# Cross attentions of a two-layer decoder: exponentials per head on ScalarE, straight from the score banks

### What is the reference?

```python
def xattn(x, context, Wq, Wk, Wv, Wo, bo):          # h heads of d = 64
    q = (x @ Wq).reshape(B, Sq, h, d).transpose(0, 2, 1, 3)
    k = (context @ Wk).reshape(B, -1, h, d).transpose(0, 2, 1, 3)
    v = (context @ Wv).reshape(B, -1, h, d).transpose(0, 2, 1, 3)
    scores = jnp.einsum('bhid,bhjd->bhij', q, k) * d ** -0.5
    attn = jax.nn.softmax(scores, axis=-1)          # over 77 keys
    out = jnp.einsum('bhij,bhjd->bhid', attn, v)
    return out.transpose(0, 2, 1, 3).reshape(B, Sq, h * d) @ Wo + bo
```

### What does the change do?

For the cross attentions of both layers VectorE takes a minimum of scores that are folded negated, so the minimum is the maximum with its sign turned; ScalarE then takes the exponential of each head from the PSUM bank, with scale -1 and that limit as bias, writes it to SBUF and collects the head's sum. The subtraction, the one exponential of the tile and VectorE's sum are gone. The bank is now emptied by ScalarE.

```diff
+EXP_BY_HEAD = (0,1,)
@@ emptied_by
+    if step[0] == "x_score":
+        return "scalar" if step[1] in EXP_BY_HEAD else "vector"
@@ VectorE, x_score
+                if l in EXP_BY_HEAD:
+                    if t >= 2:
+                        go.wait_ge(*empty("x_score", l, b, t - 2, part))
+                    e.tensor_reduce(mx[:, h0:h0 + n], sc, op=ALU.min, axis=AX.X).then_inc(x_limits_made, 1)
+                    return
                 note(e.tensor_reduce(mx[:, h0:h0 + n], sc, op=ALU.max, axis=AX.X))
                 after()
@@ VectorE, x_scale
-                go.wait_ge(probs_x_expd, number + 1)
-                note(e.tensor_reduce(rs, pv_, op=ALU.add, axis=AX.X))
-                after()
+                if l in EXP_BY_HEAD:
+                    go.wait_ge(*empty("x_score", l, b, t, len(GROUPS[l]) - 1))
+                else:
+                    go.wait_ge(probs_x_expd, x_exps(l, b, t))
+                    note(e.tensor_reduce(rs, pv_, op=ALU.add, axis=AX.X))
+                    after()
                 e.reciprocal(rs, rs).then_inc(sums_x_made, 1)
@@ ScalarE, fold_kv
-                                          scale=DH ** -0.5)
+                                          scale=-DH ** -0.5 if l in EXP_BY_HEAD else DH ** -0.5)
@@ ScalarE
+            def x_score(l, b, t, part):
+                if l not in EXP_BY_HEAD:
+                    return
+                bank = bank_of("x_score", l, b, t, part)
+                probs, mx, sums = (cross_mem[l][k][:, t % 2] for k in (4, 6, 7))
+                h0, n = GROUPS[l][part]
+                go.wait_ge(x_limits_made, x_limits(l, b, t, part))
+                if part == 0 and t >= 2:
+                    go.wait_ge(*full("x_pT", l, b, t - 2, (-(-XHEADS[l] * M // P) - 1) // TPB * TPB))
+                for h in range(h0, h0 + n):
+                    ex = e.activation(probs[:, h * M:(h + 1) * M], bank[:, (h - h0) * M:(h - h0 + 1) * M], ACT.Exp,
+                                      bias=mx[:, h:h + 1], scale=-1.0, accum_out=sums[:, h:h + 1])
+                ex.then_inc(scalar_emptied, 1)
+
             def x_exp(l, b, t):
+                if l in EXP_BY_HEAD:
+                    return
```

More of the change, by code:

```diff
@@ L662, in build @@
         probs_x_made, probs_x_expd, probs_x_scaled = sem("probs_x_made"), sem("probs_x_expd"), sem("probs_x_scaled")
+        x_limits_made = sem("x_limits_made")
         sums_x_made, probs_x_pooled = sem("sums_x_made"), sem("probs_x_pooled")
@@ L766, in w4_uses, with x_limits, x_exps @@
             return 16 * sum(w4_blocks(*g) for n, g in enumerate(W4_GROUPS) if n % 2 == i and g < (at, k0))
+        def x_limits(l, b, t, part):
+            before = [m for m in EXP_BY_HEAD if m < l]
+            return sum(BATCH * NT * len(GROUPS[m]) for m in before) + (b * NT + t) * len(GROUPS[l]) + part + 1
+        def x_exps(l, b, t):
+            return (sum(m not in EXP_BY_HEAD for m in range(l)) * BATCH + b) * NT + t + 1
         def cross_tile(l, b, t):
@@ L1980, in scalar_program @@
                   "out_both": out_both, "ctxT": ctxT, "fold_kv": fold_kv, "fold_A": fold_A, "fold_V": fold_V,
-                  "fp4w_T": fp4w_T, "x_T": x_T, "x_exp": x_exp, "x_pT": x_pT, "b_T": b_T, "b_gate": b_gate,
+                  "fp4w_T": fp4w_T, "x_T": x_T, "x_score": x_score, "x_exp": x_exp, "x_pT": x_pT, "b_T": b_T, "b_gate": b_gate,
                   "b_hT": b_hT_, "f_T": f_T, "f_gate": f_gate, "f_hT": f_hT_})
```

### What did one profiled run look like?

The page is one execution under the profiler, slowest core; times in us unless marked ns, Lnnn a source line. Parts: engine busy times, 40 slices in busy tenths (PEclk is TensorE's granted clock), DMA queues, the critical chain, the costliest instruction groups (busy, mean ns, idle before and its releaser), DMA issues. The chain is left out here.

```text
span 2890.3 us, 41795 instructions
## 1 busy us (share of the span) xinstructions
PE 2325.6 (80%) x15518; PEld 1364.8 (47%) x15518; DVE 1931.8 (67%) x4866; ACT 1397.5 (48%) x2697; POOL 705.4 (24%) x896
## 2 busy tenths in 40 slices
PE   4897879877889776688778887787988698879767
PEld 2443435434445433345345544544555355546545
DVE  2753577668465797576866668757766676678667
ACT  2454433334533343344545566645755576656411
POOL 0010002100022002221023432434444354435323
PEclk8898989979989987899989989988999899989889
DMA  6344321111412103311221121222121222120000
GB/s 169 73 113 100 93 83 30 40 47 41 123 39 52 47 2 74 88 39 26 53 54 30 40 64 29 45 58 42 32 51 35 65 55 45 30 54 9 27 31 15
DMA packets 95368, 154.65 MB, mean 54 GB/s; under 512 B 12062, under 2 KB 79782, under 8 KB 88542
## 3 DMA queue, kind: packets, MB, share of 16 engines
q1 hardware_dynamic: 87358, 120.85, 18.6%
q0 software_dynamic: 7808, 31.13, 3.5%
HBM read 102.92 MB, written 49.02 MB: 53 GB/s over the span
## 5 line engine op out<-in xcount | busy, mean ns | idle before, releaser
L1789 ACT ACTIVATE prob<-bank 128x512 f32<-128x512 f32 x576 | 326.7, 600 | 334.8 <-PE bank L898 176.6
L1827 ACT ACTIVATE prob<-prob 128x512 f32<-128x512 f32 x576 | 341.3, 631 | 110.9 <-DVE prob L1397 109.5
L1343 DVE CUSTOM_DVE_ANT_0 bank<-bank,mask_qk 128x128 f32<-128x128 f32 (+3 forms) x512 | 245.1, 504 | 154.0 <-PE bank L881 152.6
L881 PE MATMUL bank<-SK,SQ 102*128 102x512 bf16 (+3 forms) x768 | 227.8, 358 | 97.2 <-DMA SK<-const_ones_rows 38.7
L898 PE MATMUL bank<-SQ,SK 105*128 105x512 bf16 (+3 forms) x768 | 238.8, 354 | 50.5 <-DMA SQ<-max_dram 15.0
L1090 PE MATMUL bank<-arena 128*128 128x385 f32 (+2 forms) x640 | 251.2, 520 | 30.6 <-DMA arena<-VO_dram 25.5
L2039 POOL TENSOR_TENSOR prob<-prob,Y 128x256 f32<-128x256 f32 (+1 forms) x320 | 208.8, 666 | 268.9 <-ACT prob L1827 266.2
L1118 PE MATMUL bank<-arena 128*128 128x256 f32 (+1 forms) x960 | 258.6, 397 | 5.2 <-ACT arena L1915 5.1
L820 PE MATMUL bank<-ident,arena 128*128 128x128 f32 (+4 forms) x772 | 132.4, 300 | 126.4 <-POOL arena L2083 41.7
L1397 DVE TENSOR_SCALAR prob<-bank 128x512 int32<-128x512 int32 x288 | 191.5, 681 | 48.6 <-PE bank L968 48.4
L1724 ACT ACTIVATE arena<-bank 128x256 f32<-128x256 f32 (+5 forms) x260 | 132.1, 511 | 189.0 <-PE bank L820 65.9
(11 more groups left out here) (206 smaller groups left out, 4543.2 us busy)
## 6 DMA issues: line engine op xcount, KB each, us to landing
qk_dram<-qk_parts SPq DMA_DIRECT2D x128, 192.0 KB, 2.8
SQ<-qk_dram SPq DMA_DIRECT2D x32, 384.0 KB
SK<-qk_dram SPq DMA_DIRECT2D x32, 384.0 KB
SQ<-qk_dram SPq DMA_DIRECT2D x32, 256.0 KB
SK<-qk_dram SPq DMA_DIRECT2D x32, 256.0 KB
A_dram<-arena SPq DMA_DIRECT2D x48, 154.0 KB
VO_dram<-arena SPq DMA_DIRECT2D x48, 154.0 KB
arena<-fp_gu_dram POOLq DMA_DIRECT2D x4, 1408.0 KB, 6.5
```

What stands on the lines that cost most here:

```text
L881: e.matmul(bank[:, 0:width], SQ[s][0:MAX_ROW, h, t * P:(t + 1) * P], SK[s][0:MAX_ROW, h, k0:k0 + width], start=True, stop=True).then_inc(r ...
L1343: masked = e.tensor_tensor_reduce(bank[:, 0:width], bank[:, 0:width], mask_qk[:, HALF - width:HALF], 1.0, NEG, ALU.add, ALU.max, to)
L1789: e.activation(prob[number % NPROB][:, :], bank[:, :], ACT.Exp).then_inc(scalar_emptied, 1)
L1827: e.activation(pr, pr, ACT.Square, bias=EPS_POW / 2, scale=0.5).then_inc(squared, 1)
```

### How long did it take before?

| | before |
|---|---|
| median of 3 runs | 2891.38 us (2889.19 to 2899.01) |
| profiled execution, its own time | 2891.56 us |
| its span | 2890.3 us |
| TensorE matmul busy | 2325.6 us (80%) |
| TensorE weight load busy | 1364.8 us (47%) |
| VectorE busy | 1931.8 us (67%) |
| ScalarE busy | 1397.5 us (48%) |
| GpSimd busy | 705.4 us (24%) |
| granted TensorE clock | 0.901 |

### What did the forecast say?

The prediction took TensorE to bound the stretches merging cross attention with another element's self-attention. It set 20 us won at the transposes against 32 us lost through late score banks: net 12 us slower, 2903 us, range 2855 to 2945 us.

### What happened to the run time?

Run time stayed within half a per cent, up by 0.29%.

| | before | after |
|---|---|---|
| median of 20 runs | 2891.3 us (2877.9 to 2899.0) | 2899.76 us (2890.1 to 2905.2) |
| ratio | 1 | 1.0029, 95% interval 1.0019 to 1.0039 |
| profiled execution, its span | 2890.3 us | 2894.2 us |
| VectorE busy | 1931.8 us | 1782.2 us |
| ScalarE busy | 1397.5 us | 1565.0 us |

A forecast was written before the change was run, and what follows sets the result against it.

The forecast's parts named there:

- 20 us won: Transposes of scaled probabilities wait 34.5 + 24.5 us for VectorE's and GpSimd's scaling; a third of those 59 us returns.
- 32 us lost: 160 score banks come free 1.0 to 1.8 us later, 224 us with queued ScalarE work; one in seven reaches TensorE.
- The chances: For the whole kernel's time: 0.36 faster by over 0.3%, 0.22 within that band, 0.42 slower.
- ScalarE's load: Exponentials by head add 3.8 us a tile on ScalarE, near 180 us over both layers, about 290 with sum reads.
- At most about 15 us can be won there: Between 420 and 560 us TensorE is busy for 125.0 of 140 us, capping the gain at about 15 us.
- The strongest way to the other side: ScalarE's idle time absorbs its bursts, most of the 59 us wait goes, near 2855 us; faster by over 0.3%: 0.36.

### Why was the prediction right?

The prediction was 2903 us, 12 us slower: 20 us won where TensorE waits for the scaled probabilities, 32 us lost because ScalarE empties the score banks later. It is 2899.8 us, 8 us or 0.29% slower. The direction is right and the net nearly so, but both terms were far too small: the gain is 78 us and the loss near 87. That they cancel to the forecast is luck. The chances didn't favour the outcome either: at 0.29% it lies just inside the band within 0.3%, which had the smallest of the three, 0.22.

**The main cause.** The change frees VectorE and shortens the softmax's chain, and that alone is worth 78 us: with one exponential a bank in place of one a head, no sums collected and everything else as in the change (the cheap exponential below; it leaves out the softmax's sums), the kernel took 2811.1 us beside 2889.1 before. What ScalarE does for it, 151 us more busy than in that run, costs about as much again: with it the kernel is 8 us slower than before. Of that loss about 52 us belong to collecting the sums (without them it took 2848.1 us beside 2892.2) and 34 us to sixteen instructions in place of three.

**ScalarE's load** was put at 180 us, or 290 with reads of the sums; its busy time grew by 168 us. The estimate of 0.31 us per head was for an exponential without a read. Back to back the trace has one every 0.30 us with the read, and 0.21 us without it: the read is extra, some 0.09 us, because most of its row lies under the exponentials' rows. So the 180 us are near for a wrong reason. In 140 us of the first cross attention ScalarE was to be busy for 85 to 103 us, and it was for 81.0. The lower figure adds 3.8 us for each of eight tiles to the 54.6 us of before, and seven tiles' exponentials fall into these 140 us, which makes it 81.2.

**"At most about 15 us can be won there"**, in 140 us of the first cross attention, where TensorE was idle for 15: this step failed. It took TensorE's matmul time as fixed and counted its idle time alone. With the cheap exponential the same 622 matmuls were through 15.5 us sooner, but 7.0 us of idle time were still left: 8.0 us came from idle time and 7.4 from matmul time. The whole cross attention became 19.9 us shorter (182.8 to 162.8), about half of it as matmul time: 163.7 to 154.2 us, at a granted clock of 0.98 in place of 0.94. The clock has two levels, 1.2 and 2.4 GHz, and the granted clock is its mean over a stretch, as a share of the upper one. In this cross attention it was 0.94 with 19.1 us idle, and 0.98 with 15.4 (after the change) and 8.7 (cheap exponential); in that of layer 0, element 3, 0.90 with 29.3 us idle, 0.93 with 23.9 and 0.95 with 18.4. So there a stall taken away gave back its own time and about as much again. It isn't so everywhere: the last cross attention, which runs alone, had 1.00 with 11.1 us idle after the change and 0.95 with 7.5 with the cheap exponential. Over all eight cross attentions the relief is 49 us of idle time and 30 us of matmul time.

**The 20 us won on the way to the transposes**: TensorE's wait there fell from 59.0 to 33.7 us, 25 us. The step was right for that wait and forgot the others and the clock; over all its rows TensorE waited 48 us less for VectorE, and the whole relief was 78 us.

**The 32 us lost** were reasoned from score banks that come free later, one in seven of 224 us. The loss is near 87 us: the 78 us that the relief wins, and 8 or 9 more. Beside the kernel with the cheap exponential, TensorE's wait for banks that the exponentials empty rose from 2.9 to 29.3 us, 26 us, so the banks themselves were priced near what the rows show. (Beside the kernel before it rose by 10 us, from the 19.4 us for which TensorE then waited for the subtraction; the relief and the load both act on it.) Two things are missing in the term. TensorE's wait for ScalarE's other work rose by 21 us, 10 of them for the copies of the transposed probabilities (6.9 to 16.6), which stand behind the exponentials of the next tile in ScalarE's order; the prediction named this work and priced it through the banks. And the matmuls of the eight cross attentions took 38 us longer. Later banks aren't the only way to lose: when the same exponentials were taken behind VectorE's subtraction, so that the banks came free as before, the kernel took 125 us more than before, of which an unknown part is the longer chain. Nor are the copies the main thing: with them moved to VectorE the changed kernel took 2893.4 us, 6 us less. What each kind of late work costs by itself, the runs don't show.

**The strongest way to the other side**, 2855 us if ScalarE's idle time absorbed its bursts, was real for part of the kernel: with the exponentials by head only in layer 0 for batch elements 0 and 1 it took 2874.7 us, ratio 0.9956 (0.9943 to 0.9969); with them only for elements 2 and 3 of layer 0 and 0 and 1 of layer 1, 2914.2 us. ScalarE's share doesn't tell the two apart by itself. After the change it is busy for 58% of the cross attention of layer 0, element 0, which gained 9.9 us, and for 70% of that of element 3, which lost 11.8 us; but before the change it was busy for 40% with element 2 as with element 0, and element 2 lost 5.3 us. Why the cost differs so from stretch to stretch stays open.

### What carries over to other kernels?

Work moved off a loaded engine may be worth more than the idle time that it ends on TensorE's rows (here 78 us, 49 of them idle time), and the receiving engine can eat all of it: price both sides apart, by a run in which the receiver's part is made cheap. On an engine that works in order, look at what stands behind the new instructions; here banks came free later, and a copy that TensorE waits for stood behind the next tile's exponentials. An identical order of matmuls before and after makes it possible to see a result near zero as a sum of stretches that gained and stretches that lost, and to keep the change only where it gains.

### What did the runs show of the hardware?

A sum collected by ScalarE is an instruction of its own in the trace, with a row of 0.21 us in the median (mean 0.23), but costs about 0.09 us of ScalarE between two exponentials of 77 columns (0.30 against 0.21 us from start to start). Over 768 of them that was 63 us of busy time and 52 us of the kernel's. A copy of 512 columns from PSUM took VectorE 687 ns where the copies were moved to it; ScalarE took 639 ns in the changed kernel, where they stand behind the exponentials, and 595 ns in the kernel before. Ten matmuls of 256 columns in the last tile took 4.02 us at a granted clock of 0.59 and 2.40 us at 1.00.
